# Attention scores on TensorE in another order: the second head moves between the two score products for the maxima, and PSUM banks go by age

## Chip, cores and metric

One NeuronCore of one Trainium2 chip runs the whole program. The metric is the device time of one execution in microseconds (us).

## What is computed

A layer of three parts on x of shape (8, 1024, 256): half a mixture-of-experts MLP, multi-head attention, and half an MLP again. The change touches the attention alone:

```python
xd = (x @ W_down).reshape(b, t, h, s)                 # 16 heads of size 16
keys = jnp.einsum('bthk,hik->bthi', xd, tokeys) * scale
queries = jnp.einsum('bthk,hik->bthi', xd, toqueries) * scale
values = jnp.einsum('bthk,hik->bthi', xd, tovalues)
dot = jnp.einsum('bqhs,bkhs->bhqk', queries, keys)
attn = jax.nn.softmax(dot, axis=-1)
out = jnp.einsum('bhqk,bkhs->bqhs', attn, values).reshape(b, t, e)
return out @ W_unify + b_unify
```

## The kernel before

Each engine has a queue of its own, and all five are written by one schedule, `Walk`, which is unrolled in full: 8 batches `b`, 4 groups `g` of 4 heads, and 16 steps `t` in each group (2 halves of 512 queries by 8 tiles of 128 keys), 512 steps in all. Queues keep their order; semaphores join them.

In step t the engines do this:

- TensorE (PE) makes the scores that the coming step will exponentiate (`for_exp`, L1233, `at_pd`): one product of 128 keys by 512 queries for each of the heads j = 0 to 3. The contraction has 50 rows. Heads 0 and 2 stand on array rows 0 to 49, heads 1 and 3 on rows 64 to 113, so a product of an even head and one of an odd head can run beside each other (in what follows, the lower and the upper rows).
- PE also makes scores of a step 13 ahead for the row maxima (`for_max`, L1223, `at_pb`), in two parts kh = 0 and 1 ("first and second maxima product"), each of a lower and an upper matmul. VectorE (DVE) reduces each (L1391, `maximum`); the next product into the same `at_pb` waits for that.
- PE multiplies the exponentials of this step by the values (`times_v`, L1242, `at_po`): four matmuls of 32 columns side by side, in two passes, which end the step. I call their start V; the time from V to the next V is a step's length.
- ScalarE (ACT) takes the exponential of every score tile (L1331, `at_pd` to `at_ex`) and by that frees the PSUM bank.
- At 20 of the 64 steps of a batch PE makes a *side product*, also into `at_pd`, between the two maxima products: transposes `xT` (L1251) and `v` (L1268), the products `xd` (L1259) and `qk` (L1263) for the next batch, and the output projection `u` (L1281) of the batch before. ACT reads them all except `u`, which DVE reads (L1472). `side_at` is the table: in g = 0, u at steps 2, 3, 10, 11, xT at 6 to 9, xd at 12, 13, 14; in g = 1, xd at step 1 and qk at 5 to 8; in g = 2, v at 2, 3, 5, 6. The last batch prepares no next one, and the first has no u.

The scores and the side products share three PSUM banks, `pd[0..2]` (`BANKS = 3`). Each use waits until the bank's last user is read (`s_free[bank]`). `Walk.parts` and `Walk.place` choose the banks. In a step with a side product the heads 0, 1, 2, 3 take banks 0, 1, 0, 1 and the side product bank 2. So the first product of a step waits for the exponential of head 2 of the step before, and the second for that of head 3, the last one. In a *bare step*, one with no side product, head 0 is cut into two halves of 256 queries, which take banks 0 and 1, with head 1 in bank 2 between them.

```python
                def step(self, b, par, g, t, coming, first, second, done, a, side, ahead, last):
                    for part in first:
                        for_exp(*coming, part)
                    if ahead:
                        for_max(*ahead, 0)
                    if a:
                        side_product(a)
                    if ahead:
                        for_max(*ahead, 1)
                    for part in second:
                        for_exp(*coming, part)
                    times_v(b, par, g, t, done)
```

Of the kernel before, what the change touches and what calls it, by code (L numbers as in the profile page):

```python
# [814 lines left out]
GH = 4  # L815
# [94 lines left out]
class Banks:  # L910


    def __init__(self):
        self.taken, self.all = [0] * BANKS, 0

    def take(self, bank):
        tile = Tile(self.all, bank, self.taken[bank])
        self.all += 1
        self.taken[bank] += 1
        return tile  # L920
# [9 lines left out]
def attention(nc, k, w, x_in, x_out, NBAT):  # L930
# [16 lines left out]
    with ExitStack() as ctx:  # L947
# [96 lines left out]
        class Walk:  # L1044
# [3 lines left out]
            def __init__(self, eng, do):  # L1048
# [10 lines left out]
                self.ready = self.parts(True) + self.parts(False)  # L1059
# [6 lines left out]
            def parts(self, first, split=False):  # L1066

                if not first:
                    return [Part(j, slice(0, NQ), self.banks.take(j % 2)) for j in (2, 3)]
                if not split:  # L1070
                    return [Part(j, slice(0, NQ), self.banks.take(j % 2)) for j in (0, 1)]
                return [Part(0, slice(0, NQ // 2), self.banks.take(0)), Part(1, slice(0, NQ), self.banks.take(2)),
                        Part(0, slice(NQ // 2, NQ), self.banks.take(1))]
# [7 lines left out]
            def phase(self, do, b, par, g, prev=True, last=False):  # L1081
                for t in range(ST):
                    done = self.ready[-1].tile
                    ends = last and g == 3
                    b1, g1 = next_unit(b, g)
                    coming = (b, g, t + 1) if t < ST - 1 else (b1, g1, 0)
                    ahead = (b, g, t + LEAD) if t + LEAD < ST else (b1, g1, t + LEAD - ST)
                    if ends and t + LEAD >= ST:
                        ahead = None
                    task, a, side = side_at(g, t, prev, last), None, self.side  # L1090
                    first, second = [], []
                    if not (ends and t == ST - 1):
                        first = self.parts(True, split=not task)
                    if task and task[0] in ("xT", "xd", "qk", "v"):
                        a = self.place(task, b + 1, 1 - par, g)
                    elif task and task[0] == "u" and g == 0:
                        a = self.place(task, b - 1, 1 - par, g)
                    elif task:
                        a = self.place(task, b, par, g)
                    if first:  # L1100
                        second = self.ready = self.parts(False)
                    do.step(b, par, g, t, coming, first, second, done, a, side, ahead, last)
# [9 lines left out]
        def _(eng):  # L1112
# [54 lines left out]
            class Do:  # L1167
# [15 lines left out]
                def step(self, b, par, g, t, coming, first, second, done, a, side, ahead, last):  # L1183
# [27 lines left out]
        def _(eng):  # L1211
# [73 lines left out]
            class Do:  # L1285
# [18 lines left out]
                def step(self, b, par, g, t, coming, first, second, done, a, side, ahead, last):  # L1304
                    for part in first:
                        for_exp(*coming, part)
                    if ahead:
                        for_max(*ahead, 0)
                    if a:
# [3 lines left out]
                    for part in second:  # L1313
# [10 lines left out]
        def _(eng):  # L1324
# [30 lines left out]
            class Do:  # L1355
# [13 lines left out]
                def step(self, b, par, g, t, coming, first, second, done, a, side, ahead, last):  # L1369
                    for part in sorted(first, key=lambda part: (part.j, part.at.start)):  # L1370
# [3 lines left out]
                    for part in second:  # L1374
# [9 lines left out]
        def _(eng):  # L1384
# [90 lines left out]
            class Do:  # L1475
# [24 lines left out]
                def step(self, b, par, g, t, coming, first, second, done, a, side, ahead, last):  # L1500
# [30 lines left out]
        def _(eng):  # L1531
# [67 lines left out]
            class Do:  # L1599
# [14 lines left out]
                def step(self, b, par, g, t, coming, first, second, done, a, side, ahead, last):  # L1614
# [68 lines left out]
```

## Time and profile before

| | |
|---|---|
| median of 3 runs | 2719.72 us (2717.54 to 2721.9) |
| profiled execution, own time | 2721.87 us |
| its span | 2720.1 us |
| PE, DVE, ACT, POOL busy | 96%, 75%, 65%, 34% |
| first to last matmul of `times_v` in the attention | 651.7 to 2134.8 us |

Matmuls are pipelined and their ends modelled, so a busy PE is not at its peak. The weight loads (PEld) say more: each has a start of its own, and a load that waits for a semaphore starts late.

### The profile page before, as it was taken

The numbers are of one execution on the slowest core, as the hardware profiler recorded it, in microseconds if no ns is written. First come the engines' busy times: TensorE is split into PE (matmuls) and PEld (weight loads), VectorE is DVE, ScalarE is ACT, GpSimd is POOL, SyncE is SP. The second block draws the span as 40 slices with busy tenths as digits, with TensorE's granted clock in tenths as the row PEclk, the third lists the DMA queues.
The fourth block names the chain that finished last, engine by engine and source line by source line (L and its number), as shares of the span: only waits on it lengthen the run. The fifth ranks groups of instructions, "written<-read, shape, count | busy, mean of one in ns | idle before, by whom it ended". The sixth has DMA issues, their size and how long they took to land. (4 is left out here: it accounts for less than half of the span.)

```text
span 2720.1 us, 46722 instructions
## 1 busy us (share of the span) xinstructions
PE 2600.2 (96%) x17379; PEld 1638.1 (60%) x17379; DVE 2048.6 (75%) x3471; ACT 1774.7 (65%) x3620; POOL 919.0 (34%) x975
## 2 busy tenths in 40 slices
PE   7999999967999999999999999999999699999998
PEld 6888899953344444444444443444444388888998
DVE  5656546848898898898998988978998266655586
ACT  4444456733787886877887877868878444444576
POOL 2333334641332342333323323322212143332364
PEclk9999999986999999999999999999999799999999
DMA  4421114515234143242341341432331332221353
GB/s 116 101 71 58 61 53 136 158 52 102 49 76 94 48 97 73 59 101 52 80 102 37 82 105 50 74 80 61 76 68 44 111 87 64 69 71 32 89 158 96
DMA packets 191811, 216.86 MB, mean 80 GB/s; under 512 B 56364, under 2 KB 152804, under 8 KB 191584
## 3 DMA queue, kind: packets, MB, share of 16 engines
q1 hardware_dynamic: 156176, 169.03, 26.6%
q0 software_dynamic: 35408, 44.84, 5.9%
q8 instruction: 138, 2.26, 0.4%
q14 instruction: 89, 0.73, 0.1%
HBM read 114.54 MB, written 48.57 MB: 60 GB/s over the span
## 5 line engine op out<-in xcount | busy, mean ns | idle before, releaser
L1391 DVE TENSOR_REDUCE at_mxc<-at_pb 128x2 f32<-128x1024 f32 x1024 | 1210.6, 1219 | 163.6 <-PE at_pb L1223 154.2
L1331 ACT ACTIVATE at_ex<-at_pd 128x512 f32<-128x512 f32 (+1 forms) x2418 | 1111.0, 534 | 302.9 <-PE at_pd L1233 293.5
L1233 PEld LDWEIGHTS at_pd<-at_qa,at_ka 50*128 50x128 f32 x2418 | 326.7, 184 | 488.5 <-ACT at_ex L1331 391.8
L1233 PE MATMUL at_pd<-at_qa,at_ka 50*128 50x512 f32 (+1 forms) x2418 | 570.6, 422 | 4.8 <-ACT at_ex L1331 4.8
L699 ACT ACTIVATE f_ml_h<-f_ml_pL,b1T 128x512 f32<-128x512 f32 (+1 forms) x384 | 243.8, 635 | 494.1 <-PE f_ml_pL L763 494.1
L614 DVE TENSOR_TENSOR f_ml_hl<-f_ml_h,f_ml_hh 128x512 fp32r<-128x512 f32 (+1 forms) x384 | 282.3, 735 | 367.4 <-ACT f_ml_hh L702 366.6
L1242 PE MATMUL at_po<-at_ex,at_va 128*32 128x512 f32 x4096 | 546.4, 605 | 0.0
L1223 PE MATMUL at_pb<-at_ka,at_qa 48*128 48x512 f32 x2048 | 477.3, 449 | 41.7 <-DVE at_mxc L1391 27.2
L776 PE MATMUL f_ml_pA<-f_wh,f_ml_hh 128*128 128x256 f32 (+1 forms) x1408 | 411.5, 292 | 0.0
L778 PE MATMUL f_ml_pA<-f_wl,f_ml_hh 128*128 128x256 f32 (+1 forms) x1408 | 396.8, 282 | 0.0
L779 PE MATMUL f_ml_pA<-f_wh,f_ml_hl 128*128 128x256 f32 (+1 forms) x1408 | 396.7, 282 | 0.0
L1223 PEld LDWEIGHTS at_pb<-at_ka,at_qa 48*128 48x128 f32 x2048 | 241.9, 187 | 196.5 <-DVE at_mxc L1391 140.1
L761 PE MATMUL f_ml_pL<-f_ml_xTh,f_wh 128*128 128x512 f32 (+1 forms) x768 | 283.6, 369 | 5.8 <-DVE f_ml_xTl L608 5.8
L762 PE MATMUL f_ml_pL<-f_ml_xTl,f_wh 128*128 128x512 f32 (+1 forms) x768 | 283.7, 369 | 0.0
L763 PE MATMUL f_ml_pL<-f_ml_xTh,f_wl 128*128 128x512 f32 (+1 forms) x768 | 280.7, 365 | 0.0
L776 PEld LDWEIGHTS f_ml_pA<-f_wh,f_ml_hh 128*128 128x128 f32 (+1 forms) x1408 | 260.8, 185 | 12.9 <-issue 5.9
L778 PEld LDWEIGHTS f_ml_pA<-f_wl,f_ml_hh 128*128 128x128 f32 (+1 forms) x1408 | 260.9, 185 | 4.3
L779 PEld LDWEIGHTS f_ml_pA<-f_wh,f_ml_hl 128*128 128x128 f32 (+1 forms) x1408 | 260.5, 185 | 0.0
L527 POOL DMA_INDIRECT f_table<-tokid,f_ml_put x128 | 130.9, 1023 | 298.9 <-DVE f_ml_put L321 235.6
L702 ACT ACTIVATE f_ml_hh<-f_ml_h 128x512 fp32r<-128x512 f32 (+1 forms) x384 | 222.2, 579 | 12.2
L1575 POOL DMA_DIRECT2D at_rscr<-at_tot x63 | 37.1, 589 | 388.6 <-DVE at_tot L1418 376.1
L1242 PEld LDWEIGHTS at_po<-at_ex,at_va 128*32 128x32 f32 x4096 | 80.6, 108 | 143.2 <-issue 140.3
(123 smaller groups left out, 2645.6 us busy)
## 6 DMA issues: line engine op xcount, KB each, us to landing
f_wraw<-in_L_ffn_w SPq DMA_DIRECT2D x128, 256.0 KB, 3.3
at_qa<-at_parts SPq DMA_DIRECT2D x384, 64.0 KB, 2.5
at_ka<-at_parts SPq DMA_DIRECT2D x384, 64.0 KB, 2.6
at_oscr<-at_os POOLq DMA_DIRECT2D x63, 256.0 KB, 2.4
f_ml_xr<-in_L_attn_x SPq DMA_DIRECT2D x16, 512.0 KB
f_ml_xs<-in_L_attn_x SPq DMA_DIRECT2D x16, 512.0 KB, 4.6
x<-f_ml_yo SPq DMA_DIRECT2D x16, 512.0 KB, 5.5
at_xr<-x SPq DMA_DIRECT2D x16, 512.0 KB, 5.3
```

Of the source, the lines that this page charges most:

```text
L614: eng.tensor_tensor(hl[h % RING][:, 0:w], h32[h % 2][:, 0:w], hh[h % RING][:, 0:w].bitcast(F32), ALU.subtract).then_inc(s_lo.sem, 1)
L761: eng.matmul(out, W1(wh[wb], c, h), xTh[b][:, c, 0:w], start=(c == 0), stop=False)
L762: eng.matmul(out, W1(wh[wb], c, h), xTl[b][:, c, 0:w], start=False, stop=False)
L763: mm = eng.matmul(out, W1(wl[wb], c, h), xTh[b][:, c, 0:w], start=False, stop=(c == DT - 1))
L776: eng.matmul(out, hi, W2(wh[wb], h), start=(h == 0 and j % 2 == 0), stop=False, skip_group_check=True)
L778: eng.matmul(out, hi, W2(wl[wb], h), start=False, stop=False, skip_group_check=True)
L779: mm = eng.matmul(out, lo, W2(wh[wb], h), start=False, stop=(h == HT - 1), skip_group_check=True)
L1223: mm = eng.matmul(pb[kh][:, e * NQ:(e + 1) * NQ], qa[g][rows, qh, p, qt * P:(qt + 1) * P], ka[g][rows, p, kh * NQ:(kh + 1) * NQ], start=Tr ...
L1233: eng.matmul(pd[n.bank][:, part.at], ka[g][rows, p, kt * P:(kt + 1) * P], qa[g][rows, qh, p, part.at], start=True, stop=True).then_inc(s_f ...
L1242: mm = eng.matmul(po[VW * j:VW * (j + 1), :], va[par][:, kt, GH * g + j, :], ex[t % 2][:, j, :], start=(kt == 0), stop=(kt == NT - 1), ski ...
L1331: eng.activation(ex[t % 2][:, part.j, part.at], pd[n.bank][:, part.at], ACT.Exp).then_inc(s_free[n.bank].sem, 1)
L1391: eng.tensor_reduce(mxc[:, t // NT, kh, t % NT::NT], pb[kh][:, :].rearrange("p (e k) -> p e k", e=2), AX.X, ALU.max, negate=True).then_inc ...
```

## The change

Three things change, all in `Walk` and in the `step` of each engine.

1. The banks go by age. `Banks.take` adds `oldest`, which moves on by two (modulo three) after a step that took five tiles and stays after one that took six. So `take(0)`, `take(1)`, `take(2)` at the start of a step name the banks that were taken third from last, second from last and last.
2. In bare steps head 0 still comes in two halves, now next to each other; head 1 whole follows the first maxima product, where it came between the halves before.
3. Steps with turned rows (xT and v) get the same form: two halves of head 0, first maxima product, head 1, side product, second maxima product, heads 2 and 3. They had heads 0 and 1 whole at their start. They now take six tiles. Steps with xd, qk or u keep their order and change banks only.

```diff
     def __init__(self):
-        self.taken, self.all = [0] * BANKS, 0
+        self.taken, self.all, self.oldest, self.start = [0] * BANKS, 0, 0, 0
+
+    def next_step(self):
+        start = self.all
+        if start - self.start < 2 * BANKS:
+            self.oldest += BANKS - 1
+        self.start = start
 
     def take(self, bank):
+        bank = (self.oldest + bank) % BANKS
         tile = Tile(self.all, bank, self.taken[bank])
...
-            def parts(self, first, split=False):
-
-                if not first:
-                    return [Part(j, slice(0, NQ), self.banks.take(j % 2)) for j in (2, 3)]
-                if not split:
-                    return [Part(j, slice(0, NQ), self.banks.take(j % 2)) for j in (0, 1)]
-                return [Part(0, slice(0, NQ // 2), self.banks.take(0)), Part(1, slice(0, NQ), self.banks.take(2)),
-                        Part(0, slice(NQ // 2, NQ), self.banks.take(1))]
+            def part(self, j, bank, start=0, stop=NQ):
+                return Part(j, slice(start, stop), self.banks.take(bank))
...
-                    first, second = [], []
-                    if not (ends and t == ST - 1):
-                        first = self.parts(True, split=not task)
+                    first, second, third = [], [], []
+                    more = not (ends and t == ST - 1)
+                    self.banks.next_step()
+                    turned = task and task[0] in ("xT", "v")
+                    if more and task and not turned:
+                        first = [self.part(0, 0), self.part(1, 1)]
+                    elif more:
+                        first = [self.part(0, 0, 0, NQ // 2), self.part(0, 1, NQ // 2)]
+                        second = [self.part(1, 2)]
                     if task and task[0] in ("xT", "xd", "qk", "v"):
-                        a = self.place(task, b + 1, 1 - par, g)
+                        a = self.place(task, b + 1, 1 - par, g, 0 if turned else 2)
...
-                    if first:
-                        second = self.ready = self.parts(False)
-                    do.step(b, par, g, t, coming, first, second, done, a, side, ahead, last)
+                    if more:
+                        third = self.ready = [self.part(2, int(bool(turned))), self.part(3, 1 + bool(turned))]
+                    do.step(b, par, g, t, coming, (first, second, third), done, a, side, ahead, last)
...
-                    for part in first:
+                    for part in parts[0]:
                         for_exp(*coming, part)
                     if ahead:
                         for_max(*ahead, 0)
+                    for part in parts[1]:
+                        for_exp(*coming, part)
                     if a:
                         side_product(a)
                     if ahead:
                         for_max(*ahead, 1)
-                    for part in second:
+                    for part in parts[2]:
                         for_exp(*coming, part)
                     times_v(b, par, g, t, done)
```

On PE, two steps with an xd product before (steps 12 and 13 of g = 0 in the second batch); `at_pd0` to `at_pd2` are the three banks:

```order
L1233 MATMUL at_pd0<-at_qa0,at_ka0 128x512
L1233 MATMUL at_pd1<-at_qa0,at_ka0 128x512
L1223 MATMUL at_pb0<-at_ka1,at_qa1 128x512 x2
L1259 MATMUL at_pd2<-at_xT,at_wd 128x512 x2
L1223 MATMUL at_pb1<-at_ka1,at_qa1 128x512 x2
L1233 MATMUL at_pd0<-at_qa0,at_ka0 128x512
L1233 MATMUL at_pd1<-at_qa0,at_ka0 128x512
L1242 MATMUL at_po<-at_ex0,at_va1 32x512 x4
L1233 MATMUL at_pd0<-at_qa0,at_ka0 128x512
L1233 MATMUL at_pd1<-at_qa0,at_ka0 128x512
```

The same place on PE in the changed kernel (its `for_exp` is L1242, `for_max` L1232, xd L1268, `times_v` L1251):

```order
L1242 MATMUL at_pd2<-at_qa0,at_ka0 128x512
L1242 MATMUL at_pd0<-at_qa0,at_ka0 128x512
L1232 MATMUL at_pb0<-at_ka1,at_qa1 128x512 x2
L1268 MATMUL at_pd1<-at_xT,at_wd 128x512 x2
L1232 MATMUL at_pb1<-at_ka1,at_qa1 128x512 x2
L1242 MATMUL at_pd2<-at_qa0,at_ka0 128x512
L1242 MATMUL at_pd0<-at_qa0,at_ka0 128x512
L1251 MATMUL at_po<-at_ex0,at_va1 32x512 x4
L1242 MATMUL at_pd1<-at_qa0,at_ka0 128x512
L1242 MATMUL at_pd2<-at_qa0,at_ka0 128x512
```

The order is the same, but the first two products after `at_po` no longer take the banks of heads 2 and 3 of the step before; they take that of its side product and that of its head 2.

On PE, a bare step before (the last of g = 0):

```order
L1233 MATMUL at_pd0<-at_qa1,at_ka1 128x256
L1233 MATMUL at_pd2<-at_qa1,at_ka1 128x512
L1233 MATMUL at_pd1<-at_qa1,at_ka1 128x256
L1223 MATMUL at_pb0<-at_ka1,at_qa1 128x512 x2
L1223 MATMUL at_pb1<-at_ka1,at_qa1 128x512 x2
L1233 MATMUL at_pd0<-at_qa1,at_ka1 128x512
L1233 MATMUL at_pd1<-at_qa1,at_ka1 128x512
L1242 MATMUL at_po<-at_ex1,at_va1 32x512 x4
```

And the same step in the changed kernel:

```order
L1242 MATMUL at_pd2<-at_qa1,at_ka1 128x256
L1242 MATMUL at_pd0<-at_qa1,at_ka1 128x256
L1232 MATMUL at_pb0<-at_ka1,at_qa1 128x512 x2
L1242 MATMUL at_pd1<-at_qa1,at_ka1 128x512
L1232 MATMUL at_pb1<-at_ka1,at_qa1 128x512 x2
L1242 MATMUL at_pd2<-at_qa1,at_ka1 128x512
L1242 MATMUL at_pd0<-at_qa1,at_ka1 128x512
L1251 MATMUL at_po<-at_ex1,at_va1 32x512 x4
```

Head 1 has moved behind the first maxima product. Heads 2 and 3 still reuse the banks of the two halves of head 0. In steps with turned rows heads 2 and 3 take the banks of the second half and of head 1, and the transposes that of the first half.

## Rows read from the trace of the kernel before

**Rows 1.** The page, part 1: busy time, share of the span, instructions

```profile
PE 2600.2 (96%) x17379; PEld 1638.1 (60%) x17379; DVE 2048.6 (75%) x3471; ACT 1774.7 (65%) x3620; POOL 919.0 (34%) x975
```

**Rows 2.** Instruction groups by form, PE, 616 to 2150 us: busy us, mean ns

```profile
L1281 PE MATMUL at_pd<-at_wu,at_aT 128*128 128x256 f32 x256 | 66.6, 405 | 1.6 <-issue 1.6
L1259 PE MATMUL at_pd<-at_xT,at_wd 128*128 128x512 f32 x112 | 55.5, 618 | 0.0
L1263 PE MATMUL at_pd<-at_xn,at_qk 128*128 128x512 f32 x56 | 31.5, 645 | 0.0
```

**Rows 3.** Waits of weight loads, 616 to 2140 us: total us, times, longest

```profile
PEld at_pd L1233 <- ACT at_ex L1331: 391.8, 505, 1.4
```

**Rows 4.** Timeline of a bare step: start us, length us, instructions merged (x), [idle before]

```profile
1205.08 0.16 PEld L1242 LDWEIGHTS at_po<-at_ex,at_va 128*32 128x32 f32 x8 [0.24 <-issue]
1206.07 0.30 PEld L1233 LDWEIGHTS at_pd<-at_qa,at_ka 50*128 50x128 f32 x3 [0.84 <-issue]
1206.49 2.13 ACT L1331 ACTIVATE at_ex<-at_pd 128x256 f32<-128x256 f32 x5 [0.36 <-PE at_pd L1233]
1206.49 0.66 ACT L1331 ACTIVATE at_ex<-at_pd 128x256 f32<-128x256 f32 x2 [0.36 <-PE at_pd L1233]
1206.70 0.19 PEld L1223 LDWEIGHTS at_pb<-at_ka,at_qa 48*128 48x128 f32 x2 [0.22 <-DVE at_mxc L1391]
1206.85 2.36 DVE L1391 TENSOR_REDUCE at_mxc<-at_pb 128x2 f32<-128x1024 f32 x2 [0.20 <-PE at_pb L1223]
1206.93 0.46 PEld L1233 LDWEIGHTS at_pd<-at_qa,at_ka 50*128 50x128 f32 x2
1207.63 0.16 PEld L1242 LDWEIGHTS at_po<-at_ex,at_va 128*32 128x32 f32 x8 [0.25 <-issue]
```

**Rows 5.** Timeline of an xd step behind another xd step

```profile
1064.27 0.16 PEld L1242 LDWEIGHTS at_po<-at_ex,at_va 128*32 128x32 f32 x8 [0.36 <-issue]
1064.37 1.09 ACT L1331 ACTIVATE at_ex<-at_pd 128x512 f32<-128x512 f32 x2
1065.26 0.43 PEld L1233 LDWEIGHTS at_pd<-at_qa,at_ka 50*128 50x128 f32 x2 [0.84 <-ACT at_ex L1331]
...
1068.76 0.16 PEld L1242 LDWEIGHTS at_po<-at_ex,at_va 128*32 128x32 f32 x8 [0.38 <-issue]
```

**Rows 6.** Timeline of the xd step behind a bare step (g = 1, t = 1)

```profile
1078.31 0.16 PEld L1242 LDWEIGHTS at_po<-at_ex,at_va 128*32 128x32 f32 x8 [0.24 <-DVE at_os L1447]
1079.31 0.31 PEld L1233 LDWEIGHTS at_pd<-at_qa,at_ka 50*128 50x128 f32 x2 [0.84 <-ACT at_ex L1331]
...
1082.68 0.16 PEld L1242 LDWEIGHTS at_po<-at_ex,at_va 128*32 128x32 f32 x8 [0.37 <-issue]
```

**Rows 7.** Timeline, the first two weight loads of a u and a qk step

```profile
1029.66 0.43 PEld L1233 LDWEIGHTS at_pd<-at_qa,at_ka 50*128 50x128 f32 x2 [0.84 <-ACT at_ex L1331]
...
1095.07 0.43 PEld L1233 LDWEIGHTS at_pd<-at_qa,at_ka 50*128 50x128 f32 x2 [0.84 <-ACT at_ex L1331]
```

**Rows 8.** Timeline of an xT step (first two rows) and a v step

```profile
1038.27 0.16 PEld L1242 LDWEIGHTS at_po<-at_ex,at_va 128*32 128x32 f32 x8 [0.24 <-issue]
...
1041.37 0.16 PEld L1242 LDWEIGHTS at_po<-at_ex,at_va 128*32 128x32 f32 x8 [0.25 <-issue]
...
1128.00 0.16 PEld L1242 LDWEIGHTS at_po<-at_ex,at_va 128*32 128x32 f32 x8 [0.31 <-issue]
1129.00 0.43 PEld L1233 LDWEIGHTS at_pd<-at_qa,at_ka 50*128 50x128 f32 x2 [0.84 <-ACT at_ex L1331]
1129.25 0.29 PEld L1223 LDWEIGHTS at_pb<-at_ka,at_qa 48*128 48x128 f32 x2
1129.33 0.64 PE L1223 MATMUL at_pb<-at_ka,at_qa 48*128 48x512 f32 x2
1129.90 0.66 PE L1268 MATMUL at_pd<-ident,at_xn 128*128 128x128 f32 x4
1131.15 0.16 PEld L1242 LDWEIGHTS at_po<-at_ex,at_va 128*32 128x32 f32 x8 [0.31 <-issue]
```

More of the change, by code:

```diff
@@ L1058, in __init__ @@
                 do.first()
-                self.ready = self.parts(True) + self.parts(False)
+                self.ready = [self.part(j, j % 2) for j in range(GH)]
                 do.lead(0, 0, self.ready)
@@ L1181, in lead, with step @@
                         load_head(0, 2, j)
-                def step(self, b, par, g, t, coming, first, second, done, a, side, ahead, last):
+                def step(self, b, par, g, t, coming, parts, done, a, side, ahead, last):
                     if g == 2 and t == 0:
@@ L1302, in lead, with step @@
                         for_exp(b, g, 0, part)
-                def step(self, b, par, g, t, coming, first, second, done, a, side, ahead, last):
-                    for part in first:
+                def step(self, b, par, g, t, coming, parts, done, a, side, ahead, last):
+                    for part in parts[0]:
                         for_exp(*coming, part)
@@ L1367, in lead, with step @@
                         exponentials(0, part)
-                def step(self, b, par, g, t, coming, first, second, done, a, side, ahead, last):
-                    for part in sorted(first, key=lambda part: (part.j, part.at.start)):
+                def step(self, b, par, g, t, coming, parts, done, a, side, ahead, last):
+                    for part in (*parts[0], *parts[1]):
                         exponentials(t + 1, part)
@@ L1373, in step @@
                         side_out(a)
-                    for part in second:
+                    for part in parts[2]:
                         exponentials(t + 1, part)
@@ L1498, in lead, with step @@
                     pass
-                def step(self, b, par, g, t, coming, first, second, done, a, side, ahead, last):
+                def step(self, b, par, g, t, coming, parts, done, a, side, ahead, last):
                     if ahead:
@@ L1612, in lead, with step @@
                     pass
-                def step(self, b, par, g, t, coming, first, second, done, a, side, ahead, last):
+                def step(self, b, par, g, t, coming, parts, done, a, side, ahead, last):
                     past = (b, g, 0) if t >= NT else (*before(b, g), 1) if b or g else None
```

## The prediction, made before the changed kernel ran

> **What bounds the kernel now.** I read the page first: PE is busy 96% of the span and no other engine comes near [rows 1], so the attention is paced by PE or by what PE waits for. The list of waits says which: weight loads of the scores waited 505 times for an exponential, 392 us in all [rows 3]. That sum is mostly no loss, because a load that waits while PE still streams `times_v` costs nothing. So I went to the timeline of single steps and asked which load starts late after PE has run dry.
>
> *A bare step* takes 2.55 us from V to V (1205.08 to 1207.63) [rows 4]. The reader can close a circle in it. The first score load starts 0.99 us after V (1206.07); every timeline below shows this same 0.99, so it is what the two passes of `times_v` take. The first half's exponential starts 0.42 later (1206.49), the two halves take 0.66 together and end at 1207.15. The second load of the row at 1206.93 (0.46 long, a lone load being 0.18) starts at 1206.93 + 0.46 - 0.18 = 1207.21, right behind that end: it is head 3, which waits for the bank of the second half. V comes 0.42 after it. 0.99 + 0.42 + 0.66 + 0.06 + 0.42 = 2.55. Nothing else in the step closes: ACT works 2.13 of the 2.55 us, and DVE 2.36 or less, since the two reductions overlap a little and it still waits 0.20 for PE [rows 4].
>
> *A step with xd, qk or u* is bound by PE's own queue, with one hole. In the xd step of [rows 5] the first two score loads are one row of 0.43 us. Two loads on different array rows that wait for nothing start together and would be a row of about 0.19 (the maxima loads at 1206.70 [rows 4]). So head 1 starts 0.24 late, at 1065.51. The two exponentials of the step before run from 1064.37 to 1065.46 [rows 5]: head 1 waits for the last of them, since it takes head 3's bank. The maxima product, the side product and all behind them queue in order after it. That the 0.24 is paid in full, two xd steps show: with a row of 0.43 the step takes 4.49 us [rows 5], with a row of 0.31, 0.12 less late, it takes 4.37 [rows 6], 0.12 less.
>
> **The change part by part.**
>
> *Banks by age, in xd, qk and u steps.* Head 0 now takes the bank of the side product or of head 1 of the step before, head 1 that of head 2, whose exponential ends half a microsecond earlier than head 3's (1064.37 plus half of 1.09 or a little more, about 1064.97 [rows 5]), before the first load at 1065.26. So both load together and the hole closes. The side product takes head 3's bank, freed at 1065.46, and comes only after the first maxima product, later than that even when everything is 0.24 earlier. Head 0's new predecessor, a side tile, is read by ACT or DVE about when V starts; head 0 loads 0.99 later.
> Per batch: u 4 x 0.24, qk 4 x 0.24 [rows 7], xd 3 x 0.24 behind other side steps [rows 5] and 0.12 behind a bare step [rows 6]: 0.96 + 0.96 + 0.84 = 2.76 us. Each kind occurs in 7 of the 8 batches: xd has 112 records at 4 a step (two matmuls in two passes) and qk 56 at 2, 28 steps each; u has 256 at 8, 32 products, of which two stand in the last group's end and two behind the steps [rows 2]. 7 x 2.76 = **-19.3 us**. What is next behind the hole is PE's queue itself: the second maxima product comes after a side product of at least 0.85 us, when DVE has long finished.
>
> *Bare steps.* The circle above has no link that changes. The first half still starts when `times_v` lets it, heads 2 and 3 still take the banks of the two halves, and ACT still takes 0.66 for them. Moving head 1 behind the first maxima product delays it by about one product of 512 columns; I take 0.22 us between two matmuls of 512 columns on the same rows (worked out below), so it starts 0.56 after the first load (0.11 load, 0.11 and 0.12 for the two halves, 0.22), its result is ready 0.44 later, 1.00 after the first load, where ACT wants it at about 0.42 + 0.66 - 0.11 = 0.97. ACT starts it 0.03 late and has 0.42 idle at the end of the step, which covers that. The second maxima product waits for DVE until 1206.70, 0.63 after the first load; head 1 on the upper rows is streaming then, until 0.78, and is through before the upper maxima matmul is wanted. From 1206.70 the rest would reach V at 1206.70 + 0.23 + 0.11 + 0.21 + 0.11 = 1207.36 (pair to pair 0.23 as in the rows at 1206.70 and 1206.93, a load, a stream, and the turn to `times_v`), 0.27 before the V seen. So up to 0.27 us more there costs nothing. Cost: **0**. If that cover were gone, every 0.01 us more would cost 3.7 us, for there are 369 bare steps (512 - 28 xd - 28 qk - 30 u - 28 xT - 28 v = 370, and the first has no V before it).
>
> *Steps with turned rows.* PE's chain: first load at 0.99, halves at 1.10 and 1.22, first maxima product at 1.34, head 1 at 1.56, transposes 0.32 behind it (1.88). The 0.32 is from the v step: the second maxima matmul starts at 1129.33 + 0.64 - 0.39 = 1129.58 and the transposes at 1129.90 [rows 8]. From the transposes to V it was 1131.15 - 1129.90 = 1.25. So the step takes 3.13 us, against 3.10 (xT) and 3.15 (v) now [rows 8], 3.125 in the mean. Head 3's new wait, for head 1's exponential, ends at 1.56 + 0.44 + 0.60 + 0.05 = 2.65, before PE comes to it at 2.8; the transposes' wait for the first half ends at 0.99 + 0.42 + 0.38 + 0.05 = 1.84. Both come in time, by 0.15 and 0.04 us. 56 x 0.01 = **+0.6 us**. Bounds: 3.10 to 3.24 (one more weight load of 0.11 in the open), -1.4 to +6.4 us.
>
> The 0.22 between two matmuls on the same rows is the one link that the trace shows only indirectly. In the v step head 1's load starts at 1129.25 and, its load being in the open, it streams from 1129.36. The upper maxima matmul behind it, on the same rows, starts at 1129.58, and its load, the second of the row at 1129.25, runs from 1129.25 + 0.29 - 0.19 = 1129.35 [rows 8], beside head 1's stream. So a load is hidden behind a matmul on its own rows here, and the spacing is 0.22. [...]
>
> **Sum:** -19.3 + 0.6 = -18.7 us. The profiled execution took 2721.9, so 2703.2 against it; the median of the runs is 2719.7, so 2701.0 against that. I say 2701.3.
>
> **The rivals.**
>
> *A. The same rows in a row cost a load.* The order is now half, half, lower maxima, all on the lower rows, and upper maxima, head 1 on the upper ones. If head 1's load is in the open, 0.11 more per turned step, 56 x 0.11 = 6.2, and the gain is 12.5: 2707.3. For it: the changed order is new to the trace, and pairs that ran side by side are broken up. Against it: the overlapping load above. Bare steps would not feel 0.11, by the 0.27.
>
> *B. Slower.* Place: the bare step, between head 1 and head 3. Head 1 now stands in the queue before the second maxima product. If it started so late that the upper maxima matmul, then head 3 and V, passed the 0.27 of cover, each bare step would grow by the rest. At 0.05 us past the cover, 0.32 in all, the 18.7 are given back; at 0.08, three exposed loads in one step, 369 x 0.08 = 29.5, and the time is 2719.7 + 10.8 = 2730.5. It decides from three exposed loads on; the rows show at most one between two instructions.
>
> *C. The change does not do what it says.* Head 1 loads beside head 0, but the first maxima product, or the side product, is held by something that also ended just then, and the step keeps its length: 2719.7 or, with a part, above 2714. Against it: the 0.12 for 0.12 of [rows 5, 6].
>
> **How the numbers follow.** My case 0.76, with a range of its own of 2698 to 2704 (turned steps between their bounds, and the median's own scatter of 2 us); A 0.14 at 2707; C 0.05; B 0.05. The range takes in my case and A: 2697 to 2710. A difference under 0.2%, 5.4 us, can't be told from none. Faster by more than 0.2% (below 2714.3): 0.76 + 0.14 = 0.90, less 0.02 for mixtures: 0.88. Within it: C and a mild B, 0.07. Slower: 0.05.
>
> **What the changed profile would show.** Steps of xd, qk and u with a first row of two score loads of 0.19 instead of 0.43 or 0.31, and all xd steps at 4.25 us. Bare steps still at 2.55. Turned steps at 3.13. Head 0's load still 0.99 after V. What would make me wrong: a first load later than 0.99, bare steps above 2.56, or a row of two score loads that stays near 0.4.

## The result, and the profile after

| | before | after |
|---|---|---|
| median of the runs | 2720.81 us (2717.54 to 2722.92, 4 runs) | 2699.24 us (2696.81 to 2700.82, 4 runs) |
| ratio | | 0.9921, 95% interval 0.9904 to 0.9938 |
| span of the profiled execution | 2720.1 us | 2697.1 us |

Faster by 21.6 us. The forecast was 2701.3, in a range of 2697 to 2710. In a later set of runs, all on one chip, the same kernel took 2698.22 us, ratio 0.9913 (0.99 to 0.9927).

In the changed kernel `for_exp` is L1242, `for_max` L1232, `times_v` L1251, xd L1268, v L1277, the maxima L1402. The page, part 1, of after, against [rows 1]:

```profile
span 2697.1 us, 46890 instructions
PE 2578.3 (96%) x17435; PEld 1625.0 (60%) x17435; DVE 2054.3 (76%) x3471; ACT 1775.6 (66%) x3676; POOL 919.5 (34%) x975
```

The shares say nothing of where 23 us went. The waits of weight loads say more. View: waits of the weight loads of after, 616 to 2140 us, in us, times and the longest:

```profile
PEld at_pd L1242 <- issue: 387.7, 462, 1.7
...
PEld at_pd L1242 <- ACT at_ex L1342: 22.8, 60, 1.4
```

Before, 391.8 us of waiting in 505 loads were put down to an exponential [rows 3]; 22.8 in 60 are left. Most of the rest now stands under "issue", 387.7 us in 462 loads, 0.84 us each: the same time in which `times_v` streams, now with nothing to blame. So the view's sum of before was nearly all time that `times_v` covered, as the prediction read it; the loss was only the part that reached past `times_v`.

The steps, each from V to V, added up over the 511 steps of each profiled execution:

| steps | before, us | after, us | difference |
|---|---|---|---|
| xd, qk, u (28 + 28 + 30) | 358.6 | 339.7 | -18.9 |
| xT, v (28 + 28) | 175.1 | 174.0 | -1.1 |
| bare (369) | 949.0 | 946.3 | -2.7 |

Together -22.7 of the span's -23.0. The first row can be split. The 84 steps that the prediction priced took 351.9 us and take 332.7, 19.2 less; the two u steps at the end of the last group, which it left out, took 6.7 and take 7.0.

The xd step of [rows 5] in the changed kernel, timeline:

```profile
1056.48 0.16 PEld L1251 LDWEIGHTS at_po<-at_ex,at_va 128*32 128x32 f32 x8 [0.37 <-issue]
1056.59 1.08 ACT L1342 ACTIVATE at_ex<-at_pd 128x512 f32<-128x512 f32 x2
1057.48 0.18 PEld L1242 LDWEIGHTS at_pd<-at_qa,at_ka 50*128 50x128 f32 x2 [0.84 <-issue]
...
1060.73 0.16 PEld L1251 LDWEIGHTS at_po<-at_ex,at_va 128*32 128x32 f32 x8 [0.37 <-issue]
```

The row of the two score loads is 0.18 long, where it was 0.43; the last exponential ends at 1057.67, after both loads have begun, and nobody waits for it. The step takes 4.25 us, from 4.49.

A bare step (g = 3, t = 3) of after, timeline, against [rows 4]:

```profile
1164.28 0.16 PEld L1251 LDWEIGHTS at_po<-at_ex,at_va 128*32 128x32 f32 x8 [0.24 <-issue]
1165.28 0.38 PE L1242 MATMUL at_pd<-at_qa,at_ka 50*128 50x256 f32 x1
1165.29 0.50 PE L1232 MATMUL at_pb<-at_ka,at_qa 48*128 48x512 f32 x1
1165.38 0.20 PEld L1242 LDWEIGHTS at_pd<-at_qa,at_ka 50*128 50x128 f32 x2
1165.50 0.28 PE L1242 MATMUL at_pd<-at_qa,at_ka 50*128 50x256 f32 x1
1165.62 0.39 PE L1232 MATMUL at_pb<-at_ka,at_qa 48*128 48x512 f32 x1
1165.62 0.40 PE L1242 MATMUL at_pd<-at_qa,at_ka 50*128 50x512 f32 x1
1166.84 0.16 PEld L1251 LDWEIGHTS at_po<-at_ex,at_va 128*32 128x32 f32 x8 [0.25 <-issue]
```

V to V is 2.56 on these rounded starts, 2.553 in the median of all 369. But the products do not start in the order of the queue. The queue has half, half, lower maxima, upper maxima, head 1. The trace has a maxima matmul at 1165.29, right behind the first half and ahead of the second one at 1165.50. It is the upper one: its record carries the signal to DVE, which the kernel gives to the upper matmul of the two, and the one at 1165.62 carries none. Head 1, on the same upper rows, starts at 1165.62, 0.33 behind it: 0.34 behind the first load, and not 0.56 as the prediction had it.

A v step (g = 2, t = 2) of after, timeline, against [rows 8]:

```profile
1118.58 0.16 PEld L1251 LDWEIGHTS at_po<-at_ex,at_va 128*32 128x32 f32 x8 [0.29 <-ACT at_ex L1342]
1119.91 0.39 PE L1232 MATMUL at_pb<-at_ka,at_qa 48*128 48x512 f32 x1
1119.92 0.40 PE L1242 MATMUL at_pd<-at_qa,at_ka 50*128 50x512 f32 x1
1119.99 1.15 ACT L1342 ACTIVATE at_ex<-at_pd 128x256 f32<-128x256 f32 x3 [0.22 <-PE at_pd L1242]
1120.43 0.42 PEld L1277 LDWEIGHTS at_pd<-ident,at_xn 128*128 128x128 f32 x4 [0.42 <-ACT at_ex L1342]
1121.68 0.16 PEld L1251 LDWEIGHTS at_po<-at_ex,at_va 128*32 128x32 f32 x8 [0.31 <-issue]
```

Here the early head 1 buys nothing. Maxima and head 1 are under way at 1119.92, so the transposes could load about 0.32 later, at 1120.24. They load at 1120.43, because they take the first half's bank: its exponential starts at 1119.99 and takes 0.38. V to V is 3.10.

Last, a bare step where the 2.7 us come from: g = 1, t = 4, in which DVE has a transpose of maxima to do besides. View: timeline of before.

```profile
1087.79 0.16 PEld L1242 LDWEIGHTS at_po<-at_ex,at_va 128*32 128x32 f32 x8 [0.25 <-issue]
1088.50 1.22 DVE L1391 TENSOR_REDUCE at_mxc<-at_pb 128x2 f32<-128x1024 f32 x1
1089.77 0.18 PEld L1223 LDWEIGHTS at_pb<-at_ka,at_qa 48*128 48x128 f32 x2 [0.57 <-DVE at_mxc L1391]
1090.44 0.16 PEld L1242 LDWEIGHTS at_po<-at_ex,at_va 128*32 128x32 f32 x8 [0.34 <-issue]
```

And the same step of after:

```profile
1079.42 0.16 PEld L1251 LDWEIGHTS at_po<-at_ex,at_va 128*32 128x32 f32 x8 [0.24 <-issue]
1080.01 1.22 DVE L1402 TENSOR_REDUCE at_mxc<-at_pb 128x2 f32<-128x1024 f32 x1
1081.28 0.19 PEld L1232 LDWEIGHTS at_pb<-at_ka,at_qa 48*128 48x128 f32 x2 [0.45 <-DVE at_mxc L1402]
1081.97 0.16 PEld L1251 LDWEIGHTS at_po<-at_ex,at_va 128*32 128x32 f32 x8 [0.24 <-issue]
```

DVE's reduction starts 0.71 after V before, 0.59 now, and the second maxima product, which waits for it, 1.98 and 1.86. The step falls from 2.65 to 2.55. The 0.12 was inherited. Two steps earlier, in the bare step behind the xd step, the reduction of the first maxima product started 1.90 after V before (1082.68) and 1.77 now (1074.32):

```profile
1083.68 0.43 PEld L1233 LDWEIGHTS at_pd<-at_qa,at_ka 50*128 50x128 f32 x3 [0.84 <-ACT at_ex L1331]
...
1084.58 1.23 DVE L1391 TENSOR_REDUCE at_mxc<-at_pb 128x2 f32<-128x1024 f32 x1
```

```profile
1076.09 1.23 DVE L1402 TENSOR_REDUCE at_mxc<-at_pb 128x2 f32<-128x1024 f32 x1
```

(the first fence is before, the second after). Before, the second half stood ahead of the maxima product and waited for head 3's bank: its load, the third of the row, starts at 1083.68 + 0.43 - 0.18 = 1083.93, 1.25 after V. In the bare steps of after, this one and the one shown above (1165.38), that load is 1.10 after V. Before, it was later than 1.20 in 97 of the 369 bare steps, behind side steps and behind steps with extra DVE work, and after in none but the first. Four kinds of step that follow such a one by two paid for it: g = 1, t = 4; g = 2, t = 12; g = 3, t = 4 and 12. They took 2.64 to 2.65 in the median and take 2.55. The step g = 2, t = 9, behind a copy of the value sums, went from 2.67 to 2.61.

### The profile page after: what moved, and what is told of

It is laid out like the page before. It is cut to its first block and busy times, and to the rows that moved or that the text cites. A ratio compares the mean times of both kernels' runs of the same rounds, so it can differ in the third digit from the quotient of the medians.

```text
span 2697.1 us, 46890 instructions
## 1 busy us (share of the span) xinstructions
PE 2578.3 (96%) x17435; PEld 1625.0 (60%) x17435; DVE 2054.3 (76%) x3471; ACT 1775.6 (66%) x3676; POOL 919.5 (34%) x975
## 5 line engine op out<-in xcount | busy, mean ns | idle before, releaser
L1402 DVE TENSOR_REDUCE at_mxc<-at_pb 128x2 f32<-128x1024 f32 x1024 | 1214.2, 1219 | 134.8 <-PE at_pb L1232 131.9
L1242 PE MATMUL at_pd<-at_qa,at_ka 50*128 50x512 f32 (+1 forms) x2474 | 644.2, 396 | 4.3 <-ACT at_ex L1342 4.3
L1242 PEld LDWEIGHTS at_pd<-at_qa,at_ka 50*128 50x128 f32 x2474 | 324.9, 185 | 485.5 <-issue 387.7
L1232 PE MATMUL at_pb<-at_ka,at_qa 48*128 48x512 f32 x2048 | 569.7, 470 | 34.6 <-DVE at_mxc L1402 18.5
L1251 PE MATMUL at_po<-at_ex,at_va 128*32 128x512 f32 x4096 | 546.4, 605 | 0.0
L1232 PEld LDWEIGHTS at_pb<-at_ka,at_qa 48*128 48x128 f32 x2048 | 266.7, 187 | 187.9 <-DVE at_mxc L1402 134.8
L1251 PEld LDWEIGHTS at_po<-at_ex,at_va 128*32 128x32 f32 x4096 | 80.6, 108 | 141.2 <-issue 112.2
```

Source lines behind the costliest of these rows:

```text
L1232: mm = eng.matmul(pb[kh][:, e * NQ:(e + 1) * NQ], qa[g][rows, qh, p, qt * P:(qt + 1) * P], ka[g][rows, p, kh * NQ:(kh + 1) * NQ], start=Tr ...
L1242: eng.matmul(pd[n.bank][:, part.at], ka[g][rows, p, kt * P:(kt + 1) * P], qa[g][rows, qh, p, part.at], start=True, stop=True).then_inc(s_f ...
L1251: mm = eng.matmul(po[VW * j:VW * (j + 1), :], va[par][:, kt, GH * g + j, :], ex[t % 2][:, j, :], start=(kt == 0), stop=(kt == NT - 1), ski ...
L1402: eng.tensor_reduce(mxc[:, t // NT, kh, t % NT::NT], pb[kh][:, :].rearrange("p (e k) -> p e k", e=2), AX.X, ALU.max, negate=True).then_inc ...
```

## The experiments

Each kernel was timed beside the kernel before on the same chip; times are medians, ratios to the kernel before with their 95% interval. Different sets ran on different chips, so between sets the ratios and the lengths of the steps say more than the times. Counts of steps above 2.57 us leave out the few above 2.8.

**Banks by age alone.** ACT takes the two halves first, as in the kernel before.

```diff
-                    turned = task and task[0] in ("xT", "v")
+                    turned = False
...
-                        first = [self.part(0, 0, 0, NQ // 2), self.part(0, 1, NQ // 2)]
-                        second = [self.part(1, 2)]
+                        first = [self.part(0, 0, 0, NQ // 2), self.part(1, 2), self.part(0, 1, NQ // 2)]
```

> Banks by age, with the old order of products: bare steps have head 1 between the two halves of head 0 (head 1 in the youngest bank), and steps with xT and v have heads 0 and 1 whole. Theory (the gain is head 1's wait for the last exponential in xd, qk and u steps, closed by the age of the banks alone): these steps as in the changed kernel, xd 4.24 and qk 3.39 us; xT and v steps at 3.09; bare steps 2.55, but those with extra DVE work (g = 1 t = 4, g = 3 t = 4 and 12) still 2.65, because something ahead of the first maxima product again waits for the last exponential. Time 21 us below the kernel before, about 2699 to 2700. Rival (the new order is what gains, the age matters little): above 2712.

Measured: 2713.09 us, ratio 0.997 (0.9959 to 0.9982). Both were wrong: the theory's time by 13 us, and the rival, whose time this is, in its reason. The xd, qk and u steps add up to the changed kernel's 339.7 us, so the age does close the hole. But the bare steps take 962.6 us, 13.6 more than before: 162 of them take over 2.57 us, where it was 75, most of these 2.64 to 2.71, and not only those with extra DVE work but also those behind a step whose last exponential ends late. The bare step g = 0, t = 4 of this run, timeline (`for_exp` is L1241, `times_v` L1250):

```profile
1029.51 0.16 PEld L1250 LDWEIGHTS at_po<-at_ex,at_va 128*32 128x32 f32 x8 [0.36 <-issue]
1029.62 1.08 ACT L1341 ACTIVATE at_ex<-at_pd 128x512 f32<-128x512 f32 x2 [1.73 <-PE at_pd L1241]
1030.51 0.43 PEld L1241 LDWEIGHTS at_pd<-at_qa,at_ka 50*128 50x128 f32 x3 [0.84 <-DVE at_yo L1482]
1030.93 0.78 ACT L1341 ACTIVATE at_ex<-at_pd 128x256 f32<-128x256 f32 x2 [0.22 <-PE at_pd L1241]
1031.33 0.38 ACT L1341 ACTIVATE at_ex<-at_pd 128x256 f32<-128x256 f32 x1
1031.76 0.18 PEld L1241 LDWEIGHTS at_pd<-at_qa,at_ka 50*128 50x128 f32 x1 [0.21 <-ACT at_ex L1341]
1032.18 0.16 PEld L1250 LDWEIGHTS at_po<-at_ex,at_va 128*32 128x32 f32 x8 [0.24 <-issue]
```

Head 1, in the youngest bank, waits for the last exponential (until 1030.70), and the second half stands behind it in the queue, though its own bank is free. Both load 1.24 to 1.25 after V. The row at 1030.93 is the exponentials of the two halves, and the one at 1031.33 is the second of them alone.

A late second half is not enough to explain the longer step. In the kernel before it was as late in the step at 1082.68, and that step took 2.55:

```profile
1084.10 0.66 ACT L1331 ACTIVATE at_ex<-at_pd 128x256 f32<-128x256 f32 x2 [0.23 <-PE at_pd L1233]
1084.54 0.46 PEld L1233 LDWEIGHTS at_pd<-at_qa,at_ka 50*128 50x128 f32 x2 [0.20 <-ACT at_ex L1331]
1085.23 0.16 PEld L1242 LDWEIGHTS at_po<-at_ex,at_va 128*32 128x32 f32 x8 [0.24 <-issue]
```

There the two exponentials are back to back and end 2.08 after V. With the age alone the second starts only 1.82 after V and ends at 2.20, and head 3's load follows at 2.25, where the circle has it at 2.13. What differs is head 1: it loaded at 1.00 before and loads at 1.24 here, it has 512 columns, and it stands ahead of the second half. ACT waits for the products by one count (`s_full`, in the order of PE's queue), so the second half's exponential needs head 1's product to be complete too. All bare steps say the same. Where the second half loads later than 1.20 with head 1 not ahead of it and late, no step takes more than 2.56 us (97 steps before, 91 with the order alone, the next run). Where head 1 is that late ahead of it, none takes less than 2.65 (87 steps here). The new order puts head 1, and with it the youngest bank, behind both halves and so out of the circle. A kernel with a count of its own for the second half was not run, so how much of this is the count and how much the order of PE's queue is open.

**The order alone.**

```diff
-            self.oldest += BANKS - 1
+            self.oldest += 0
```

> The changed kernel's order of products, with banks that do not move with age (every step starts at bank 0 again). Theory: in xd, qk and u steps head 1 again takes the bank of head 3 of the step before and loads 0.24 us late, but for the steps behind xT and v steps, whose head 3 stands in another bank: about 3 us below the kernel before, 2716 to 2718. Bare steps 2.55 and the ones with extra DVE work 2.65. Rival (order gains): below 2708.

Measured: 2719.59 us, ratio 0.9993 (0.9984 to 1.0003): no difference from the kernel before. By steps, xd, qk and u 357.5 us, 1.1 less than before, with the one u step behind an xT step at 4.26 as expected; xT and v 174.3; bare 950.5. The rival fell. Of the 3 us expected, 2 show in the steps; two long steps among the bare ones (described in the last section) take as much back. The bare steps with extra DVE work stayed at 2.65, as expected: this kernel and the changed one differ in the banks alone, so those 0.1 us are the banks' too.

**One wait put back.** Head 1 in xd, qk and u steps takes the youngest bank; order unchanged. `self.age` sorts the banks by their last use and `take(i)` names the i-th oldest; the side product of these steps takes the middle one.

```diff
-                        first = [self.part(0, 0), self.part(1, 1)]
+                        first = [self.part(0, 0), self.part(1, 2)]
...
-                        third = self.ready = [self.part(2, int(bool(turned))), self.part(3, 1 + bool(turned))]
+                        third = self.ready = [self.part(2, int(bool(turned))), self.part(3, 1 + (bool(task)))]
```

> The changed kernel with one thing undone in xd, qk and u steps only: head 1 takes the youngest bank, the one of head 3 of the step before, and the side product the middle one; head 3 then follows head 1 in its bank, as in xT and v steps. Order of products unchanged everywhere. Theory: 0.24 us more in each of these steps, 0.12 in the xd step behind a bare one, 19 us in all, so about 2718; all other steps as in the changed kernel, the bare ones with extra DVE work at 2.55 too. Rival (the wait is not what costs; PE's queue would be late by something else): within 5 us of the changed kernel's 2699.

Measured: 2717.31 us, ratio 0.9986 (0.9977 to 0.9996). The xd, qk and u steps add up to 358.2 us, 18.5 more than in the changed kernel; bare steps 946.7 and turned ones 174.0, as there. Only the xd step behind a bare one paid less than expected, 0.03 for 0.12. An xd step of this run, its first two weight loads (`for_exp` is L1240):

```profile
1062.93 0.41 PEld L1240 LDWEIGHTS at_pd<-at_qa,at_ka 50*128 50x128 f32 x2 [0.84 <-issue]
```

The hole is back (0.41, where the changed kernel has 0.18), and it alone is worth the change's main term.

**xT and v steps with heads 0 and 1 whole.**

```diff
-                    turned = task and task[0] in ("xT", "v")
+                    turned = False
```

> The changed kernel, but xT and v steps keep heads 0 and 1 whole at their start like xd, qk and u steps (the side product then has a free bank of its own). Theory: in the changed kernel these steps are held at 3.105 us by the transposes' wait for the first half's exponential (they load 0.05 us behind its end); here the transposes go at 1.66 after V instead of 1.85, and head 3's wait for head 1's exponential takes over at 3.09: 56 x -0.015, 1 us less than the changed kernel, about 2698. Rival (PE's own queue sets 3.105, splitting helps it): 3.13 or more, 2701.

Measured: 2696.08 us, ratio 0.9908 (0.9892 to 0.9925), which these times can't tell from the changed kernel's. The steps can: 3.093 for xT and 3.097 for v, from 3.107 and 3.106. The v step g = 2, t = 2, timeline:

```profile
1119.03 0.16 PEld L1251 LDWEIGHTS at_po<-at_ex,at_va 128*32 128x32 f32 x8 [0.30 <-ACT at_ex L1342]
1120.69 0.42 PEld L1277 LDWEIGHTS at_pd<-ident,at_xn 128*128 128x128 f32 x4 [0.37 <-issue]
1121.39 0.50 PEld L1242 LDWEIGHTS at_pd<-at_qa,at_ka 50*128 50x128 f32 x2
1122.13 0.16 PEld L1251 LDWEIGHTS at_po<-at_ex,at_va 128*32 128x32 f32 x8 [0.24 <-issue]
```

The transposes load 1.66 after V, not 1.85, and the wait has moved to head 3 (the row of 0.50 at 1121.39: its second load starts at 1121.71, behind head 1's exponential). So the third part of the change shows no gain of its own here.

**Where head 0 is cut.** If the bare step is the circle of the prediction, the place of the cut moves it.

```diff
-                        first = [self.part(0, 0, 0, NQ // 2), self.part(0, 1, NQ // 2)]
+                        first = [self.part(0, 0, 0, 160), self.part(0, 1, 160)]
```

> The changed kernel with head 0 cut at column 160 instead of 256, in bare steps and in xT and v steps. Theory (a bare step is a circle: first result after V, exponentials of the two parts, head 3's load behind the second, V): the first part's result comes 96 columns, 0.04 us, earlier, its exponential starts at 1.375 after V instead of 1.415, the second one's at 1.58, and ends at 2.04 instead of 2.07. Bare steps 2.52 instead of 2.553, but for some 40 that DVE holds at 2.60: 330 x -0.034 = -11. In xT and v steps the transposes wait for the first part's exponential, which ends 0.12 earlier: 3.00 instead of 3.105, -6. Together about 2682. Rival (PE's queue or DVE holds the bare step at 2.55 and the circle only looks closed): bare steps stay at 2.55, 2693 or more.

> The same with the cut at 192. Circle theory: bare steps 2.53, 330 x -0.023 = -7.5; xT and v steps 3.03, -4.5: about 2687. Rival as for the cut at 160.

> The same with the cut at 128. Circle theory: the second part, now 384 columns, has its result only at about 1.58 after V, after ACT is free (1.54), so its exponential ends at 2.065: bare steps 2.545, -3; xT and v steps 3.0, -5: about 2691, slower than the cut at 160. If the circle were ACT's own time alone, the shorter first part would be better without end: 2675.

| cut at | bare, us expected / median | xT and v expected / median | time expected / median | ratio (95%) |
|---|---|---|---|---|
| 256 (changed kernel) | | 2.553 and 3.106 | 2699.24 | 0.9921 |
| 192 | 2.53 / 2.528 | 3.03 / 3.022 | 2687 / 2693.26 | 0.9901 (0.9884 to 0.9917) |
| 160 | 2.52 / 2.516 | 3.00 / 3.000 | 2682 / 2688.95 | 0.9886 (0.987 to 0.9903) |
| 128 | 2.545 / 2.556 | 3.0 / 3.045 | 2691 / 2696.56 | 0.9915 (0.9898 to 0.9932) |

The circle is shown for bare steps: those that it holds moved by hundredths as worked out, and turned back at 128, if 0.01 further than expected. The times fell short by 5.6 to 7 us at each cut, and at 192 the time alone could not have told the theory from its rival (2693 or more). At 160 the bare steps together gave 2.7 of the 11 us.

The turned steps came out as expected at 192 and 160, and not at 128 (3.045 for 3.0). The expectation had only the transposes' wait in it. At all three cuts head 3's load starts 0.05 behind the end of head 1's exponential, and V comes 0.42 to 0.44 behind that load: at 160 the exponential ends at 2.53 after V, at 128 at 2.57. The transposes load at 1.73 and 1.71 there, and with the 1.25 from them to V would allow 2.98 and 2.96. So at 160 and 128 it is head 3's wait that sets these steps, and the 3.00 at 160 was hit in part by luck.

For the missing microseconds of the bare steps, here is a bare step of the cut at 160 (g = 3, t = 3), and the one behind a copy (g = 3, t = 1), timelines:

```profile
1161.67 0.16 PEld L1251 LDWEIGHTS at_po<-at_ex,at_va 128*32 128x32 f32 x8 [0.25 <-ACT at_ex L1342]
1163.05 0.66 ACT L1342 ACTIVATE at_ex<-at_pd 128x160 f32<-128x160 f32 x2 [0.39 <-PE at_pd L1242]
1164.19 0.16 PEld L1251 LDWEIGHTS at_po<-at_ex,at_va 128*32 128x32 f32 x8 [0.24 <-ACT at_ex L1342]
...
1156.44 0.16 PEld L1251 LDWEIGHTS at_po<-at_ex,at_va 128*32 128x32 f32 x8 [0.25 <-DVE at_os L1458]
1158.48 0.19 PEld L1232 LDWEIGHTS at_pb<-at_ka,at_qa 48*128 48x128 f32 x2 [0.64 <-DVE at_mxc L1402]
1159.16 0.14 PEld L1251 LDWEIGHTS at_po<-at_ex,at_va 128*32 128x32 f32 x6 [0.38 <-ACT at_ex L1342]
```

2.52 in the first, 2.72 in the second, where it was 2.60; there the second maxima product waits for DVE until 2.04 after V. In a shorter circle DVE has less time to catch up. Steps above 2.57 us rose from 41 to 81: 41 bare ones behind a copy of the value sums went from 2.60 to 2.73, and 40 with the small work on maxima from 2.55 to 2.64. My expectation held the first at 2.60 and forgot the second.

**Cut at 160, xT and v steps whole.**

```diff
-                    turned = task and task[0] in ("xT", "v")
+                    turned = False
...
-                        first = [self.part(0, 0, 0, NQ // 2), self.part(0, 1, NQ // 2)]
+                        first = [self.part(0, 0, 0, 160), self.part(0, 1, 160)]
```

> Cut at 160 in bare steps only; xT and v steps with heads 0 and 1 whole, as in the run before of that kind (3.093). Theory: bare steps as with the cut at 160 elsewhere, 2.52; xT and v steps stay at 3.09, so about 5 us above the kernel that cuts both at 160: 2685 to 2687.

Measured: 2692.73 us, ratio 0.9903 (0.9886 to 0.9919), 3.8 above the kernel that cuts in both kinds of step, on the same chip; bare steps 2.518, xT 3.094, v 3.099. The intervals of the two ratios overlap, but the turned steps add up to 173.4 us against 168.0. So with the better cut the third part of the change does pay: the exponentials of the two parts end earlier, head 1's behind them too, and both waits of these steps are for exponentials.

**The copy shared between DVE and ACT.**

```diff
-                eng.tensor_copy(os_[:, :], po[:, :]).then_inc(s_o.sem, 1)
+                eng.wait_ge(s_o.sem, s_o.at(2 * half(b, g, t // NT) + 1))
+                eng.tensor_copy(os_[:, 0:NQ // 2], po[:, 0:NQ // 2]).then_inc(s_o.sem, 1)
...
+            def values_half(b, g, qh):
+                eng.wait_ge(s_pv.sem, s_pv.at(ST * unit(b, g) + NT * (qh + 1)))
+                if half(b, g, qh):
+                    eng.wait_ge(s_os.sem, s_os.at(16 * half(b, g, qh)))
+                eng.activation(os_[:, NQ // 2:], po[:, NQ // 2:], ACT.Copy).then_inc(s_o.sem, 1)
...
+                    if t % NT == 0 and (b or g or t):
+                        values_half(*((b, g, 0) if t else (*before(b, g), 1)))
```

> The changed kernel with the cut at 160 (the run before of that kind took 2689), and with the copy of the value sums from PSUM (128x512, on DVE, 0.68 us, once in 8 steps) shared: ACT copies columns 256 to 511 at the start of the next step, in the gap before its first exponential, and DVE the other half behind it. Theory (with the shorter circle, the bare steps behind the copy are held by DVE: 2.73 instead of 2.52, 64 of them, because the second maxima product waits for a reduction that the copy has made late): DVE is 0.34 us shorter there, these steps fall to 2.52 to 2.60, 64 x -0.13 to -0.21 = -8 to -13 us: 2676 to 2681. Rival (ACT's copy, 0.38 us, does not fit into its gap and delays the first exponential by as much as DVE gains): 2686 or more.

Measured: 2683.8 us, ratio 0.9862 (0.9846 to 0.9877), above the expected 2676 to 2681 and below the rival's 2686. It is 1.4% below the kernel before and the fastest here by its median. The cut at 160 had a ratio of 0.9886 on another chip, and the two intervals just overlap; the steps show the gain. The step behind the copy (g = 3, t = 1), timeline:

```profile
1155.62 0.16 PEld L1251 LDWEIGHTS at_po<-at_ex,at_va 128*32 128x32 f32 x8 [0.25 <-issue]
1157.38 0.19 PEld L1232 LDWEIGHTS at_pb<-at_ka,at_qa 48*128 48x128 f32 x2 [0.35 <-DVE at_mxc L1411]
1158.14 0.16 PEld L1251 LDWEIGHTS at_po<-at_ex,at_va 128*32 128x32 f32 x8 [0.24 <-issue]
```

2.52 us, from 2.72: the second maxima product loads 1.76 after V, not 2.04. The counts on which the semaphore of the copy is waited for are doubled. The expectation counted 64 such steps; 23 of them, nearly all steps with a side product or behind one, were not long with the cut at 160, so 41 x 0.21 = 8.6 was to be had. The steps in which ACT copies grew from 2.51 to 2.55, so the copy does not quite fit its gap, and 6.1 us came of it (bare steps 943.6 to 937.5).

**The changed kernel again**, beside the last one.

> The changed kernel once more, beside the one above on the same chip, for the difference of the two. 2697 to 2700, ratio 0.992 to the kernel before.

Measured: 2698.22 us, ratio 0.9913 (0.99 to 0.9927).

## Why the prediction was right

The steps gave -22.7 us where the sum said -18.7. The main term was right in mechanism and size. The two small ones were off by 2.7 and 1.7 us, both to the same side, and 2699.24 is near 2701.3 because they are small.

*The main term*, head 1 freed of the wait for the last exponential in xd, qk and u steps: -19.3 forecast for 84 steps, -19.2 found in them (-18.9 with the two left out), and put back alone it costs 18.5. The slope read off two xd steps of the old trace, 0.12 for 0.12 [rows 5, 6], held for qk and u steps too.

*Bare steps.* "No link that changes" was right of the circle, 2.553 after as before, and the three cuts show the circle itself. The cost of 0 was mis-sized: they gave 2.7 us. I let the one step of [rows 4], with its 0.27 of cover, stand for all 369, and 75 of them took 2.60 to 2.74 before, held by DVE. And I left out a wait of the old order: in 97 bare steps the second half loaded 0.10 to 0.15 late for head 3's bank, and the lower maxima matmul behind it. This does not reach V in its own step. It reaches DVE, which carries it through two or three steps until one with extra DVE work pays for it. With the steps of over 2.8 us, of which after has three and before one, counted as 2.553, bare steps fell from 947.8 to 943.8.

*The new order of bare steps* I costed at nothing and took for harmless. The run with the age alone shows what it is for: without it bare steps take 16 us more with the same banks. The prediction did not price age and order apart, and so missed that most of the gain needs both: -8 and -1 apart, -22 together.

*Turned steps.* +0.6 forecast, -1.1 found, 3.106 for 3.13. The step that failed is the chain "halves at 1.10 and 1.22, first maxima product at 1.34, head 1 at 1.56". Head 1 was at 1.34, since the upper maxima matmul (1.00) did not wait for the second half (1.22). What I had called a gate in time by 0.04, the transposes' wait for the first half, was the one that held: 1.84 forecast, 1.85 measured, and with the 1.25 to V it gives 3.10. That the whole step came out 0.02 from the forecast is luck, for it was set by a link that the forecast had as idle.

*Sums.* 3.13 against 3.125 is 0.005, so 56 steps make 0.3 and not 0.6. Under B three exposed loads are 0.33, which is 0.06 past the cover and not 0.08: 22 us, about 2723, and not 2730.5. The first moves the forecast by 0.3, the second not at all.

*Rival A* (a load in the open behind a matmul on the same rows) did not come: head 1's load, the second of the row at 1165.38, begins at 1165.39, beside the upper maxima matmul. That one's own load lies in the open: its record is 0.50 long, that of the lower one, loaded 0.11 ahead of its start, 0.39. So by estimate it streams from 1165.40; head 1 starts at 1165.62, 0.22 after that. In this step too, then, a load lies beside a matmul on its own rows. *Rival B* needed head 1 late by 0.32; it came 0.22 earlier than the prediction's chain had it. Bare steps did grow in the run with the age alone, where a wait and not a load held the queue. *Rival C* did not come.

## What to carry to other kernels

When PSUM banks are handed round by a fixed table, ask of each first product of a step whose read it waits for, and give it the bank that was taken longest ago; then place the product that gets the youngest bank behind work that nothing short waits for. Where the reader waits by one count, every product ahead in the queue is part of what it waits for; the 87 bare steps above in which such a product came late took 2.65 us or more. Price the two together: apart they were worth -8 and -1 us here, together -22. And close the circle of a step in the trace before calling it bound by an engine: PE was 96% busy in all of these kernels, and the bare step still moved with the place of a cut in one head (2.516 to 2.556 us). A shorter circle brought the next engine's rare extra work into the open here (steps above 2.57 us rose from 41 to 81), so count the steps that have it.

## What the runs showed of the hardware that was not expected

- Matmuls on different array rows did not always start in the order of the queue; "queues keep their order", above, says too much of PE. In the changed kernel's bare step the upper maxima matmul starts at 1165.29, ahead of the second half at 1165.50 and of the lower maxima matmul at 1165.62, both of which stand before it. It starts ahead of the second half in 356 of the 358 bare steps of that profile that have all their matmul records. A load that waited for a semaphore did hold the next one, on the other rows: in the run with the age alone head 1's load, on the upper rows, waits until 1030.75, and the second half, on the lower rows, with its bank free since 1030.22, loads at 1030.76. In all 87 bare steps of that run counted above as late, the two loads start within 0.01 us of each other.
- Their ends, as DVE saw them, did come in the order of the queue. Only the upper one of two maxima matmuls signals to DVE. In the v step of after above it starts at 1119.58, and its record ends at 1120.08; the lower one starts at 1119.91 and ends, 0.39 later, at 1120.30. DVE is idle from 1120.12, and starts 0.05 behind the lower one:

```profile
1120.35 1.23 DVE L1402 TENSOR_REDUCE at_mxc<-at_pb 128x2 f32<-128x1024 f32 x1 [0.23 <-PE at_pb L1232]
```

  So it is in the 27 of those 356 bare steps in which DVE was done before the upper one's record ends: the reduction starts 0.05 behind the end of the lower one's record, and 0.26 to 0.28 behind that of the upper one.

- In the changed kernel's bare step head 1 starts 0.33 after the upper maxima matmul on the same rows (1165.29 and 1165.62), and its load, from 1165.39, lies between the two starts. By estimate, 0.11 of the 0.33 is the upper one's own load in the open (its record of 0.50 less the lower one's of 0.39), and 0.22 its stream.
- In all eight profiles of kernels that split head 0 in the turned steps, the bare step g = 2, t = 14 took 3.1 to 3.9 us in one or two batches of the eight. In the changed kernel's first batch DVE sat idle before a reciprocal:

```profile
780.92 0.25 DVE L1429 RECIPROCAL at_tot<-at_tot 128x16 f32<-128x16 f32 x1 [0.94 <-DMA at_tot<-at_oscr]
```

  The totals come by a DMA that POOL issues at 777.63 (L1578), behind four normalisations of rows (L180, 770.11 to 774.97). The four profiles without that split (before, the age alone, turned steps whole, and these with the cut at 160) have no such step. That the split is the cause, and how, was not tested.
